# Self-attention: the second scan of the maxima moved ahead of the step's late job on TensorE

## The chip, the cores and the metric

The kernel runs on one core of one Trainium2 chip, as one launch. The core has TensorE (PE in the rows; its weight loads are PEld), VectorE (DVE), ScalarE (ACT), GpSimd (POOL) and the sync engine SP, which here only issues DMAs. The metric is the device time of one execution in microseconds; the number compared is the median over runs of the same kernel.

## The reference, cut to what matters

A block of a diffusion transformer on 4 sequences of 1024 tokens, 256 wide: a conditioned layer norm, self-attention, cross-attention to 64 context tokens, and a feed-forward layer. The change touches self-attention only, 16 heads of 64:

```python
def _attn(xq, ctx, wq, wkv, wo, bo):
    q = _heads(xq @ wq)
    k, v = jnp.split(ctx @ wkv, 2, axis=-1)
    ...
    q = _rope(q, sq, cq)
    k = _rope(k, sk, ck)
    sim = jnp.einsum('bhnd,bhmd->bhnm', q, k) * DH ** (-0.5)
    a = jax.nn.softmax(sim, axis=-1)
    o = jnp.einsum('bhnm,bhmd->bhnd', a, v)
    ...
    return o @ wo + bo
```

## The kernel before

Work goes by pairs of heads: 8 pairs in each of 4 sequences, so 32 pairs. A softmax needs the maximum of every row of scores before the exponentials, so each score is computed twice: once roughly, with the high halves of q and k alone, to find the row maxima (the **scans**), and once with the full split precision, with the maximum taken off (the **scores**).

The phase is one loop over a counter t from -2 to 32 (`run`), and each round of it has 8 steps s. In step s of round t, TensorE is handed, in this order (`body`):

1. `qk`: the 16 matmuls of the scores of pair t for this step, in the four banks `scores` (L918, and L922 which takes the maximum off);
2. `scan(t, u, s, 0)`: the first scan of the step, two matmuls (one for each head) in the two banks `tops` (L901), for pair t + 1 (in step 0 still for pair t);
3. in steps 1, 2 and 7 an **early job**: `rows` (four transposes, L862, rounds 1 to 12 only) or `sum` (L888);
4. `pv`: probabilities times values of the step before, into `o_ps` (L936);
5. a **late job**, one in every step: a quarter of the q and k projections of pair t + 2 (`proj`, L838, steps 0, 2, 3, 4), a transpose of the row maxima (`turn`, L883, steps 1 and 5), or half of a value projection (`v`, L854, steps 6 and 7). Every job writes the single bank `work`;
6. `scan(t, u, s, 1)`: the second scan of the step.

The lists of the jobs are written out by hand. An entry names the kind, its part, and how many pairs it is ahead of t; it is left out where that pair does not exist (no `proj` and `v` from round 30 on).

```python
jobs = (("proj", 0, 2), ("rows", 1, -1), ("turn", 1, 0), ("sum", 1, -1), ("proj", 1, 2), ("proj", 2, 2), ("proj", 3, 2),
        ("turn", 0, 1), ("v", 0, 2), ("sum", 0, 0), ("v", 1, 2))
early = {1: 1, 2: 3, 7: 9}
late = {0: 0, 1: 2, 2: 4, 3: 5, 4: 6, 5: 7, 6: 8, 7: 10}
```

A scan writes `tops` whole, so it waits until VectorE has reduced the scan before it (`top`, L1084, which writes `maxima`). Only the first 14 scans of pair 0, in round -1, alternate between `scores` and `tops`, since no scores are computed yet. VectorE's order in a step is `top` of the first scan; one longer operation in some steps (`low` L1111, `rope_add` L1107, `normalise` L1121); `top` of the second scan; then, where the late job was a `proj`, `rope_cos` (L1101), and after a `turn`, `negated` (L1096). ScalarE copies a projection out of `work` (`rows`, L971) before `rope_cos` reads the bank, and has `exp` (L965) at the head of every step. GpSimd adds up the probabilities (L1241) and multiplies by the sines (L1219).

The three shapes in which TensorE is used show in the rows: scans, scores and L922 are `64*128` (two heads side by side in the rows of the array), `pv` and `sum` are `128*64` (two heads side by side in its columns), `proj`, `v`, `turn` and `rows` are `128*128`.

Of the kernel before, what the change touches and what calls it, by code (L numbers as in the profile page):

```python
# [53 lines left out]
def after(eng, counter, r, n):  # L54

    eng.wait_ge(counter.sem, counter.at(r, n))  # L56


def done(eng, counter, r, n):

    if not isinstance(r, int) or counter.at(r, n) > counter.start:
        after(eng, counter, r, n)
# [530 lines left out]
def phase_self_attention(nc, io, keep, sem, o_dram, wqk_split, wv_split, ahead):  # L593

    with ExitStack() as ctx:
# [89 lines left out]
        def work_read(eng, t, n):  # L685

            while True:
                t, n = (t, n - 1) if n else (t - 1, len(jobs) - 1)
                if t < -2:
                    return  # L690
                kind, i, ahead = jobs[n]
                if here(kind, t + ahead) and (kind != "proj" or t + ahead):
                    break
            after(eng, {"proj": s_cos, "v": s_vread, "turn": s_neg, "sum": s_sread, "rows": s_mod}[kind], t + ahead, i + 1)
# [7 lines left out]
        def scan_bank(p, n):  # L702

            return scores[:, 0] if p == 0 and n < first_scans and n % 2 else tops[:]

        def max_job(t, s, second):

            return (t, 2 * KT - 2 + second) if s == 0 else (t + 1, 2 * (s - 1) + second)
# [6 lines left out]
        with nc.Block() as block:  # L715
# [107 lines left out]
            def _(pe):  # L823
                def projection(i, p):
                    zz, hf = i // 2, i % 2
                    if i == 0 and p and p % HP == 0:
                        after(pe, s_mod, 4 * (p // HP) - 1, 3)
                        after(pe, s_xlo, 4 * (p // HP) - 1, 1)
                    if i == 0 and split(p):
                        after(pe, s_qkhi, p, 1)  # L830
                        after(pe, s_qklo, p, 1)
                    elif i == 0:
                        after(pe, s_wqk, p - HP, 2)
                    steps = [(w, x, k) for k in range(KD)
                             for w, x in split_products(wqk_hi, wqk_lo, keep.xt_hi, keep.xt_lo)]
                    first = (p // HP) * N + hf * HALF
                    for m, (w, x, k) in enumerate(steps):
                        mm = nc.tensor.matmul(proj_bank(p, i), w[:, k, zz], x[:, k, first:first + HALF], start=(m == 0),  # L838
                                              stop=(m == len(steps) - 1))
                    mm.then_inc(s_proj.sem, 1)  # L840

                def values(i, p):
                    g = p // 2
                    if i == 0 and p % 2 == 0 and split(p):
                        after(pe, s_vhi, g, 1)
                        after(pe, s_vlo, g, 1)
                    elif i == 0 and p % 2 == 0:
                        after(pe, s_wv, g - HP // 2, 2)
                    for c in range(2):
                        first = (p // HP) * N + (4 * (p % 2) + 2 * i + c) * P  # L850
                        steps = [(x, w, k) for k in range(KD)
                                 for x, w in split_products(keep.xt_hi, keep.xt_lo, wv_hi, wv_lo)]
                        for m, (x, w, k) in enumerate(steps):
                            mm = nc.tensor.matmul(work[:, 2 * c * P:2 * (c + 1) * P], x[:, k, first:first + P], w[:, k],  # L854
                                                  start=(m == 0), stop=(m == len(steps) - 1))
                    mm.then_inc(s_vproj.sem, 1)

                def turn_rows(c):
                    after(pe, s_xn, c, 2)
                    for k in range(KD):  # L860
                        for j in range(2):
                            mm = nc.tensor.transpose(work[:, k * CHUNK + j * P:k * CHUNK + (j + 1) * P],  # L862
                                                     xn[:, j, k * P:(k + 1) * P], keep.ident[:])
                    mm.then_inc(s_turned.sem, 1)

                def job(t, n):
                    kind, i, ahead = jobs[n]
                    p = t + ahead
                    if not here(kind, p):
                        return  # L870
                    if kind == "proj" and p == 0:
                        projection(i, p)
                        return
                    work_read(pe, t, n)
                    if kind == "proj":
                        projection(i, p)
                    elif kind == "v":
                        values(i, p)
                    elif kind == "rows":
                        turn_rows(p)  # L880
                    elif kind == "turn":
                        after(pe, s_comb, p, i + 1)
                        nc.tensor.transpose(work[:, 0:P], row_max[i][:].rearrange("p h a -> p (h a)"), keep.ident[:]) \  # L883
                          .then_inc(s_turn.sem, 1)
                    else:
                        after(pe, s_acc, p, added[4 * i + 3])
                        for h in range(2):
                            mm = nc.tensor.matmul(work[head[h]], ones[:], sums[i][:, h], start=True, stop=True)  # L888
                        mm.then_inc(s_sum.sem, 1)

                def scan(t, u, s, second):
                    p, n = max_job(t, s, second)
                    if not real(p):
                        return
                    pu = u if s == 0 else 1 - u
                    if n == 0:
                        after(pe, s_hi, p, 2)
                    done(pe, s_mread, p, n - 1 if p == 0 and 0 < n < first_scans else n)
                    qt, j = n // 2, n % 2
                    for h in range(2):  # L900
                        mm = nc.tensor.matmul(scan_bank(p, n)[:, h], q_hi[pu][head[h], qt * P:(qt + 1) * P], k_hi[pu][head[h], half(j)],  # L901
                                              start=True, stop=True)
                    mm.then_inc(s_max.sem, 1)
# [21 lines left out]
                def pv(t, u, s):  # L925
                    hf, kp = s // 4, s % 4
                    after(pe, s_exp, t, s + 1)
                    if s == 0:
                        after(pe, s_vread, t - t % 2 + 1, 2)
                    if kp == 0:  # L930
                        done(pe, s_oraw, t, hf)
                    tokens = v[(t // 2) % 2]
                    for j in range(2):
                        for h in range(2):
                            dims = slice((t % 2) * P + h * DH, (t % 2) * P + (h + 1) * DH)
                            mm = nc.tensor.matmul(o_ps[head[h]], tokens[:, 2 * kp + j, dims], probs[s % 2][:, j, h],  # L936
                                                  start=(s % 4 == 0 and j == 0), stop=(s % 4 == 3 and j == 1))
                    mm.then_inc(s_pv.sem, 1)

                def body(t, u):  # L940
                    for s in range(STEPS):
                        if real(t):
                            qk(t, u, s)
                        scan(t, u, s, 0)
                        if s in early:
                            job(t, early[s])
                        if s and real(t):
                            pv(t, u, s - 1)
                        if s == 0 and real(t - 1):
                            pv(t - 1, 1 - u, STEPS - 1)  # L950
                        job(t, late[s])
                        scan(t, u, s, 1)

                pe.wait_ge(s_const, n_const)
                run(body)

            @block.scalar
# [1013 lines left out]
```

## Time and profile before

| | |
|---|---|
| runs | 2343.37, 2338.8, 2332.1 us |
| median | 2338.8 us |
| profiled execution, its own time | 2332.91 us |
| its span, first to last instruction | 2331.0 us |
| TensorE busy | 2179.4 us, 93% |
| GpSimd, VectorE, ScalarE busy | 73%, 67%, 48% |

The profile is of one execution, and the sum is made on it; its own time lies 5.9 us below the median, and 1.9 us above its span. Matmuls are pipelined, so the busy time of one (0.39 us, say) is longer than the distance from its start to that of the next; what a matmul takes from TensorE's time is read from the starts. A matmul of the profile's form `x2` is the two matmuls of the two heads, which start within a few nanoseconds of each other; `pv` shows as `x8`, since each of its four is recorded twice.

### The profile page before, as it was taken

The numbers are of one execution on the slowest core, as the hardware profiler recorded it, in microseconds if no ns is written. First come the engines' busy times: TensorE is split into PE (matmuls) and PEld (weight loads), VectorE is DVE, ScalarE is ACT, GpSimd is POOL, SyncE is SP. The second block draws the span as 40 slices with busy tenths as digits, with TensorE's granted clock in tenths as the row PEclk, the third lists the DMA queues.
The fourth block names the chain that finished last, engine by engine and source line by source line (L and its number), as shares of the span: only waits on it lengthen the run. The fifth ranks groups of instructions, "written<-read, shape, count | busy, mean of one in ns | idle before, by whom it ended". The sixth has DMA issues, their size and how long they took to land. (4 is left out here: it accounts for less than half of the span.)

```text
span 2331.0 us, 35084 instructions
## 1 busy us (share of the span) xinstructions
PE 2179.4 (93%) x13356; PEld 1447.6 (62%) x13356; DVE 1564.3 (67%) x1764; ACT 1122.7 (48%) x1155; POOL 1700.2 (73%) x767
## 2 busy tenths in 40 slices
PE   6699999999999999999999999997696999597998
PEld 4455555555555555555555555553695888597887
DVE  4578788777777666666666666671695999496322
ACT  3255554555455444544444444443343656345544
POOL 2388988888898889888988898897256999253111
PEclk9799999999999999999999999998898999798999
DMA  4311222122221121112111211111643454541000
GB/s 152 120 54 63 85 68 79 54 69 64 74 69 47 65 74 64 55 56 83 56 54 65 73 64 55 56 38 38 219 171 120 166 182 166 185 162 36 19 27 27
DMA packets 127800, 196.56 MB, mean 84 GB/s; under 512 B 36848, under 2 KB 91888, under 8 KB 123312
## 3 DMA queue, kind: packets, MB, share of 16 engines
q1 hardware_dynamic: 127664, 194.71, 24.6%
q8 instruction: 90, 1.47, 0.3%
q14 instruction: 46, 0.38, 0.1%
HBM read 95.57 MB, written 47.71 MB: 61 GB/s over the span
## 5 line engine op out<-in xcount | busy, mean ns | idle before, releaser
L1241 POOL TENSOR_TENSOR sums<-sums,probs 128x1024 f32<-128x1024 f32 x384 | 992.2, 2584 | 172.2 <-ACT probs L965 148.9
L1084 DVE TENSOR_REDUCE maxima<-tops 128x2 f32<-128x1024 f32 x505 | 618.9, 1225 | 420.5 <-PE tops L901 416.8
L965 ACT ACTIVATE probs<-scores 128x2048 f32<-128x2048 f32 x256 | 480.5, 1877 | 496.4 <-PE scores L922 476.1
L936 PE MATMUL o_ps<-probs,v_tokens 128*64 128x512 f32 x2048 | 493.3, 602 | 0.0
L936 PEld LDWEIGHTS o_ps<-probs,v_tokens 128*64 128x64 f32 x2048 | 129.9, 136 | 248.8 <-issue 248.3
L901 PE MATMUL tops<-k_hi,q_hi 64*128 64x512 f32 x1010 | 228.2, 448 | 11.3 <-DVE maxima L1084 9.4
L918 PE MATMUL scores<-q_hi,k_hi 64*128 64x512 f32 x1024 | 202.7, 392 | 1.8 <-DVE maxima L1084 1.3
L918 PE MATMUL scores<-q_hi,k_lo 64*128 64x512 f32 x1024 | 202.3, 391 | 0.0
L918 PE MATMUL scores<-q_lo,k_hi 64*128 64x512 f32 x1024 | 201.7, 390 | 0.0
L1236 POOL TENSOR_TENSOR sums<-probs 128x1024 f32<-128x1024 f32 x64 | 158.6, 2478 | 11.4 <-ACT probs L965 11.4
L922 PE MATMUL scores<-neg_max,fold_ones 64*128 64x512 f32 x1024 | 160.3, 390 | 0.0
L901 PEld LDWEIGHTS tops<-k_hi,q_hi 64*128 64x128 f32 x1010 | 95.4, 185 | 91.9 <-issue 44.1
L1772 POOL TENSOR_TENSOR ff_x_bias<-x_rows,ff_bias 128x256 f32<-128x256 f32 x32 | 27.8, 900 | 156.5 <-DVE ff_out_sb L1852 150.4
L1843 DVE TENSOR_TENSOR ff_h_lo<-ff_hidden,ff_h_hi 128x512 fp32r<-128x512 f32 x64 | 44.3, 692 | 130.6 <-ACT ff_h_hi L1788 130.6
L838 PE MATMUL work<-xt_hi,wqk_hi 128*128 128x512 f32 x248 | 111.2, 448 | 6.8 <-DVE wqk_lo L1125 3.4
L838 PEld LDWEIGHTS work<-xt_hi,wqk_hi 128*128 128x128 f32 x248 | 46.8, 189 | 110.5 <-issue 77.4
L922 PEld LDWEIGHTS scores<-neg_max,fold_ones 64*128 64x128 f32 x1024 | 97.0, 185 | 21.5
L918 PEld LDWEIGHTS scores<-q_lo,k_hi 64*128 64x128 f32 x1024 | 96.7, 185 | 21.9
L918 PEld LDWEIGHTS scores<-q_hi,k_lo 64*128 64x128 f32 x1024 | 96.4, 184 | 22.1
L918 PEld LDWEIGHTS scores<-q_hi,k_hi 64*128 64x128 f32 x1024 | 96.9, 185 | 17.9 <-ACT probs L965 3.8
L1219 POOL TENSOR_TENSOR k_rotated<-k_rotated,first_sin 128x1024 f32<-128x1024 f32 x32 | 103.6, 3237 | 4.7 <-DMA k_rotated<-k_rows 4.7
L1386 PE MATMUL po_acc<-po_w_hi,po_o_hi 128*128 128x256 f32 x256 | 73.7, 288 | 29.0 <-ACT po_o_hi L1359 29.0
(216 smaller groups left out, 4792.3 us busy)
## 6 DMA issues: line engine op xcount, KB each, us to landing
q_rotated<-q_rows SPq DMA_DIRECT2D x64, 256.0 KB, 2.3
k_rotated<-k_rows SPq DMA_DIRECT2D x64, 256.0 KB, 2.5
divisor<-inv_d SPq DMA_DIRECT2D x64, 256.0 KB, 3.8
o_self<-o_raw SPq DMA_DIRECT2D x32, 512.0 KB, 2.9
po_o_raw<-o_self SPq DMA_DIRECT2D x16, 1024.0 KB, 4.8
ca_q_swapped<-ca_q_rows SPq DMA_DIRECT2D x64, 256.0 KB, 2.3
o_cross<-ca_o_sb SPq DMA_DIRECT2D x32, 512.0 KB, 3.1
pc_o_raw<-o_cross SPq DMA_DIRECT2D x16, 1024.0 KB, 4.8
```

What stands on the lines that cost most here:

```text
L838: mm = nc.tensor.matmul(proj_bank(p, i), w[:, k, zz], x[:, k, first:first + HALF], start=(m == 0), stop=(m == len(steps) - 1))
L901: mm = nc.tensor.matmul(scan_bank(p, n)[:, h], q_hi[pu][head[h], qt * P:(qt + 1) * P], k_hi[pu][head[h], half(j)], start=True, stop=True)
L918: nc.tensor.matmul(scores[:, j, h], k[head[h], keys], q[head[h], half(hf)], start=(m == 0), stop=False)
L922: mm = nc.tensor.matmul(scores[:, j, h], fold[head[h]], neg[hf][head[h]], start=False, stop=True)
L936: mm = nc.tensor.matmul(o_ps[head[h]], tokens[:, 2 * kp + j, dims], probs[s % 2][:, j, h], start=(s % 4 == 0 and j == 0), stop=(s % 4 == 3 ...
L965: nc.scalar.activation(probs[s % 2][:], scores[:], ACT.Exp, scale=SCALE).then_inc(s_exp.sem, 1)
L1084: nc.vector.tensor_reduce(maxima[:, qt // 4, j, :, qt % 4:qt % 4 + 1], scan_bank(p, n), AX.X, ALU.max) \
L1219: nc.gpsimd.tensor_tensor(z_rot[n][:], z_rot[n][:], sin[:], ALU.mult).then_inc(s_sin.sem, 1)
L1236: nc.gpsimd.tensor_tensor(sums[hf][:], probs[s % 2][:, 0], probs[s % 2][:, 1], ALU.add) \
L1241: nc.gpsimd.tensor_tensor(sums[hf][:], sums[hf][:], probs[s % 2][:, j], ALU.add) \
L1386: mm = nc.tensor.matmul(acc[c][:, j], o[:, h, j * P:(j + 1) * P], w[:, h], start=(n == 0), stop=(n == len(steps) - 1))
L1843: nc.vector.tensor_tensor(h_lo[:, i % ring], hidden[:, i % ring], as_f32(h_hi[:, i % ring]), ALU.subtract).then_inc(s_lo.sem, 1)
```

## The change

In TensorE's program of each step the second scan stands ahead of the late job instead of behind it. Nothing else in the program of any engine is moved.

```diff
@@ -948,8 +948,8 @@
                             pv(t, u, s - 1)
                         if s == 0 and real(t - 1):
                             pv(t - 1, 1 - u, STEPS - 1)
+                        scan(t, u, s, 1)
                         job(t, late[s])
-                        scan(t, u, s, 1)
 
                 pe.wait_ge(s_const, n_const)
                 run(body)
```

On TensorE, a step of the full loop whose late job is a quarter of a projection. Before, from the step's first scan to the first scores of the next step:

```order
L901 MATMUL tops<-k_hi0,q_hi0 128x512 x2
L936 MATMUL o_ps<-probs1,v_tokens0 64x512 x4
L838 MATMUL work<-xt_hi,wqk_hi 128x512
...
L838 MATMUL work<-xt_hi,wqk_lo 128x512
L901 MATMUL tops<-k_hi0,q_hi0 128x512 x2
L918 MATMUL scores<-q_hi1,k_hi1 128x512 x2
```

And with the change:

```order
L901 MATMUL tops<-k_hi0,q_hi0 128x512 x2
L936 MATMUL o_ps<-probs1,v_tokens0 64x512 x4
L901 MATMUL tops<-k_hi0,q_hi0 128x512 x2
L838 MATMUL work<-xt_hi,wqk_hi 128x512
...
L838 MATMUL work<-xt_hi,wqk_lo 128x512
L918 MATMUL scores<-q_hi1,k_hi1 128x512 x2
```

The second scan has moved up past the six matmuls of the job; it stands now between `pv` and the job, and the job stands directly ahead of the next step's scores. In the steps of `v` (12 matmuls) and of `turn` (one transpose) it is the same.

In round -1, on TensorE, there are neither scores nor `pv` yet; the first scans alternate between the two places. Before, one step and the start of the next:

```order
L901 MATMUL tops<-k_hi0,q_hi0 128x512 x2
L838 MATMUL work<-xt_hi,wqk_hi 128x512
...
L838 MATMUL work<-xt_hi,wqk_lo 128x512
L901 MATMUL scores<-k_hi0,q_hi0 128x512 x2
L901 MATMUL tops<-k_hi0,q_hi0 128x512 x2
```

With the change:

```order
L901 MATMUL tops<-k_hi0,q_hi0 128x512 x2
L901 MATMUL scores<-k_hi0,q_hi0 128x512 x2
L838 MATMUL work<-xt_hi,wqk_hi 128x512
...
L838 MATMUL work<-xt_hi,wqk_lo 128x512
L901 MATMUL tops<-k_hi0,q_hi0 128x512 x2
```

Here the two scans stood together before (around the end of a step), and stand together now (within the step), with one job between them and the next two. VectorE, ScalarE, GpSimd and SP have the same instructions in the same order before and after.

## Rows read from the trace of the kernel before

**Rows 1.** The page: span, and busy time by engine.

```profile
span 2331.0 us, 35084 instructions
...
PE 2179.4 (93%) x13356; PEld 1447.6 (62%) x13356; DVE 1564.3 (67%) x1764; ACT 1122.7 (48%) x1155; POOL 1700.2 (73%) x767
```

**Rows 2.** Stretches of time: busy us by engine, granted clock, DMA.

```profile
core 0: us, PE busy (x) PEld busy (x) DVE busy (x) ACT busy (x) POOL busy (x), PEclk, DMA share, GB/s
84.00:115.00 31.00, 20.85 (x72) 12.78 (x71) 20.86 (x22) 5.99 (x9) 11.82 (x6) 0.64 0.12 48
...
650.00:1500.00 850.00, 849.61 (x5120) 478.21 (x5118) 572.14 (x552) 415.95 (x373) 751.19 (x292) 1.00 0.19 63
```

**Rows 3.** Waits of TensorE: for whom, us in total, times, longest.

```profile
PE tops L901 <- DVE maxima L1084: 9.4, 9, 1.9
...
PE work L883 <- ACT n_y L1005: 2.4, 12, 0.2
```

**Rows 4.** Timeline, a step with a projection: start, us, engine, instruction.

```profile
1002.35 0.40 PE L901 MATMUL tops<-k_hi,q_hi 64*128 64x512 f32 x2
...
1002.67 1.94 PE L936 MATMUL o_ps<-probs,v_tokens 128*64 128x512 f32 x8
...
1004.54 0.19 PEld L838 LDWEIGHTS work<-xt_hi,wqk_hi 128*128 128x128 f32 x1 [0.81 <-issue]
1004.54 0.50 PE L838 MATMUL work<-xt_hi,wqk_hi 128*128 128x512 f32 x1
1004.65 0.19 PEld L838 LDWEIGHTS work<-xt_lo,wqk_hi 128*128 128x128 f32 x1
...
1004.88 0.39 PE L838 MATMUL work<-xt_lo,wqk_hi 128*128 128x512 f32 x1
1004.88 0.19 PEld L838 LDWEIGHTS work<-xt_hi,wqk_lo 128*128 128x128 f32 x1
...
1005.78 0.39 PE L838 MATMUL work<-xt_hi,wqk_lo 128*128 128x512 f32 x1
...
1006.10 0.50 PE L901 MATMUL tops<-k_hi,q_hi 64*128 64x512 f32 x2
...
1006.21 0.60 ACT L971 ACTIVATE k_rows<-work 128x512 f32<-128x512 f32 x1 [0.95 <-PE work L838]
1006.44 0.40 PE L918 MATMUL scores<-q_hi,k_hi 64*128 64x512 f32 x2
```

**Rows 5.** Timeline, the step after it, whose late job is a turn.

```profile
1007.78 0.68 DVE L1101 TENSOR_TENSOR k_cos<-work,first_cos 128x512 f32<-128x512 f32 x1
1007.83 0.62 PE L922 MATMUL scores<-neg_max,fold_ones 64*128 64x512 f32 x4
...
1008.29 0.40 PE L901 MATMUL tops<-k_hi,q_hi 64*128 64x512 f32 x2
...
1008.62 1.94 PE L936 MATMUL o_ps<-probs,v_tokens 128*64 128x512 f32 x8
1008.73 1.23 DVE L1084 TENSOR_REDUCE maxima<-tops 128x2 f32<-128x1024 f32 x1 [0.19 <-PE tops L901]
...
1010.48 0.33 PE L883 MATMUL work<-ident_sb,row_max 128*128 128x128 f32 x1
...
1010.74 0.50 PE L901 MATMUL tops<-k_hi,q_hi 64*128 64x512 f32 x2
```

**Rows 6.** Timeline, an earlier step that also has the early job rows.

```profile
656.47 1.94 PE L936 MATMUL o_ps<-probs,v_tokens 128*64 128x512 f32 x8
...
658.60 0.33 PE L883 MATMUL work<-ident_sb,row_max 128*128 128x128 f32 x1 [0.20 <-ACT n_y L1005]
```

**Rows 7.** Timeline of round -1, from a second scan to the next job.

```profile
96.40 0.50 PE L901 MATMUL scores<-k_hi,q_hi 64*128 64x512 f32 x2
...
96.94 1.23 DVE L1084 TENSOR_REDUCE maxima<-scores 128x2 f32<-128x1024 f32 x1 [1.04 <-PE scores L901]
...
98.82 0.50 PE L838 MATMUL work<-xt_hi,wqk_hi 128*128 128x512 f32 x1 [1.69 <-DVE k_cos L1101]
```

## The prediction

> **What bounds the kernel now.** I read the page first, for who is busy: TensorE 93% of the span, the next engine, GpSimd, 73% [rows 1]. That share is over all phases, so next comes the view of stretches. In the 850 us of regular rounds TensorE is busy for 849.61 us, at a granted clock of 1.00, which is its upper level of 2.4 GHz, while GpSimd, the busiest of the rest, has 751.19 [rows 2]. There TensorE sets the pace: what its instruction stream gains or loses shows in the time, and an earlier scan is worth something only where TensorE waits for what follows from it. The view of its waits says how much that could be: the scans wait for VectorE's reduction 9 times in the whole run, 9.4 us together, and the `turn` waits 12 times for ScalarE [rows 3]. There is hardly a wait to save, so the question is what the new order costs TensorE by itself. That is read from the timeline, by the distances from start to start.
>
> **What a step costs, by its starts.** In a run of one shape two paired matmuls take 0.23 us: from the four of L922 at 1007.83 to the scan at 1008.29 are 0.46 us for two pairs [rows 5]. The job's matmuls stand (1005.78 - 1004.88) / 4 = 0.225 us apart [rows 4]. Two distances are longer.
> - From the last matmul of one shape to the first of another: job to second scan 1006.10 - 1005.78 = 0.32, first scan to `pv` 1002.67 - 1002.35 = 0.32 [rows 4]. That is 0.09 to 0.10 over the regular distance, as if the array had to run empty first.
> - From the first matmul of a shape to the next of the same shape: in the job 1004.88 - 1004.54 = 0.34, from the second scan to the scores 1006.44 - 1006.10 = 0.34 [rows 4]. That is 0.11 over. The row of the loads says why: at a change of shape the load starts with its own matmul (both at 1004.54), and the second load follows at 1004.65, 0.11 us late; within a shape a load starts with the matmul ahead of it (1004.88 and 1004.88) [rows 4]. At a change the load is not covered.
>
> So one change of shape takes 0.095 + 0.11 = about 0.20 us. The `turn` shows that both parts add up for a group that stands alone between two changes: its transpose has 128 columns, a quarter of 0.225 = 0.056, and 0.056 + 0.095 + 0.11 = 0.26, which is what stands there (1010.48 to 1010.74) [rows 5].
>
> **The change part by part.** Nothing is added or removed, and only TensorE's order changes, no DMA and no other queue. Count the changes of shape in a step. Before: scan to `pv`, `pv` to job, job to second scan; the second scan and the scores behind it have one shape. After: scan to `pv`, `pv` to second scan, second scan to job, job to scores. Four instead of three: **+0.20 us a step**. By pieces, for a projection: the lone scan takes 0.23 + 0.095 + 0.11 = 0.43 up to the job, where it took 0.34 up to the scores, and the first scores take 0.11 more: 0.43 - 0.34 + 0.11 = 0.20. `pv` to its successor and the job itself keep their distances. The trace shows no pair of 512 columns alone between two changes; the bounds are 0.32 for it (a scan that is not first of its shape, 1002.35 to 1002.67 [rows 4]) and 0.43, so a step costs between 0.09 and 0.20. I take the upper one, since the `turn`, which does stand alone, fits the full sum.
>
> How many steps: rounds 1 to 29 have 8 steps with a late job, 232. Round 30 has only its two `turn`s, 2. Round 0 has 7: its step 0 has no `pv`, and there both orders change shape twice. Together 241, times 0.20 = **+48.2 us**.
>
> What comes back:
> - The `turn` in the rounds with `rows`: it stands 658.60 - 656.47 = 2.13 us behind the start of `pv`, against 1010.48 - 1008.62 = 1.86 without [rows 5, 6], so it loses 0.27 us to ScalarE, 12 times [rows 3]. The scan that now goes ahead of it takes 0.43 and covers this: **-3.2**.
> - Steps in which VectorE is late with a maximum anyway: 9 waits, of which I take 8 in the full loop. TensorE's extra 0.20 comes out of the wait: **-1.6**; at most the 9.4 us of all waits, at least nothing.
> - Round -1. The job there follows the second scan by 98.82 - 96.40 = 2.42 us: the scan's reduction, begun at 96.94, stands ahead of `rope_cos` on VectorE, and the next job waits for that [rows 7]. With the scan issued first, the reduction runs under the job, and the next job waits for ScalarE's copy and `rope_cos` alone. Behind the start of the job's last matmul that is 0.43 + 0.60 + 0.68 = 1.71 and a few hundredths, where it was 0.32 + 2.42 = 2.74 [rows 4, 5, 7]. VectorE's own work limits the gain: two reductions and a cosine, 2 x 1.23 + 0.68 = 3.14 us a step, and the clock in this stretch averages 0.64 [rows 2]. At most 1.0 us in each of four steps, at least nothing: **-2**.
>
> Sum: 48.2 - 3.2 - 1.6 - 2 = **+41 us**. The profiled execution would go from 2332.9 to 2374; from the median of the runs, 5.9 us higher, 2338.8 + 41 = 2380.
>
> **Where the order could hurt others.** A second scan waits for VectorE's reduction of the first. Before, a whole job stood between them, except at a `turn`. After, the second scan is due where the `turn` stands, 1010.48; the reduction ends at 1008.73 + 1.23 = 1009.96, 0.52 us ahead [rows 5]. So all steps get the slack that only the `turn`'s had, and it is enough as long as the reduction starts on time. Ahead of it stands `rope_cos` of the late job, which ends later now: ScalarE starts 0.43 us after the job's last matmul starts and takes 0.60 [rows 4], the cosine 0.68 [rows 5], so about 1.75 us after that matmul. The next first scan starts 0.32 + 8 x 0.23 + 0.11 = 2.27 after it, its reduction 0.44 later at 2.71 (1008.29 to 1008.73 [rows 5]). About 1 us is left.
>
> **The rivals.**
> - *The load is covered, only the emptying remains.* Within a shape a load does go ahead under the matmul before it [rows 4]; were the job's first load to do so under the scan, a step would lose 0.09 instead of 0.20: 241 x 0.09 = 22, less the same 7, +15, 2354. Against it: at every change in the rows the load starts with its matmul [rows 4]. The Trainium skill, TensorE: Matmul & The Clock Gate, Part 2 on the weight load, says that TensorE pulls loads ahead of matmuls in flight where the row groups don't conflict or the load goes to the background buffer; by that rule 2354 would be right, and the trace agrees with it within a shape only. The Trainium skill, TensorEngine Tiling, under Key Properties of the tiling modes, says that a change of mode (not just of tile) drains TensorE; by that rule the 0.09 at least is lost, and the rows show such a gap at each change. 5%.
> - *No cost (the other side: not slower).* The gaps could belong to the waits at the head of each group and not to its shape; the groups that show a gap do begin with an instruction that waits for a semaphore. Then the number of waits a step is the same after, and only the 7 us come back: 2332, within 0.5%. It decides if the scan behind scores, which waits too, shows a gap; it shows none (0.23 [rows 5]), and the job's second matmul, which waits for nothing, shows 0.11 [rows 4]. 4%.
> - *TensorE waits for VectorE at the second scan.* If the cosines start a reduction more than 0.52 us late, the four projection steps of 30 rounds pay: at 0.3 us each, 36 us on top, 2416. The 1 us left speaks against it, as does VectorE's load of 572 in 850 us [rows 2]. 6%.
>
> **How the numbers follow.** The forecast, 2380, has 85%. Its own range: a change of shape at 0.18 to 0.21 us (-5 to +2), the give-back between nothing and three times what I take of the small waits (+7 to -7), and the runs of one kernel, which lie within 6 us of their median: 2366 to 2392. That leaves out the rivals, 15% together, and a little of its own ends. Less than 0.5%, or 12 us, can't be told from no change here: faster 1%, within 0.5% 5%, slower 94%.
>
> **What would show it.** In the changed kernel's timeline: `pv` to second scan as `pv` to job before (1.87); second scan to job 0.43; the first scores to the next 0.34; steps of a projection at 6.1 to 6.2 us, where they were 5.94 (1002.35 to 1008.29); still no wait at L901 in the regular rounds, and TensorE as dense as before, with the same number of instructions. The prediction is wrong if the lone scan takes 0.32 us (2354), or if waits of L901 for L1084 appear in hundreds.

## The result, and the profile after

| | before | changed |
|---|---|---|
| runs, us | 2343.37, 2338.8, 2332.1, 2338.3, 2350.42 | 2385.85, 2369.0, 2366.46, 2372.06, 2366.45 |
| median | 2338.8 | 2369.0 |
| ratio, 95% interval | | 1.0133 [1.0091, 1.0174] |
| profiled execution | 2332.91 | 2385.85 |
| span of it | 2331.0 | 2383.9 |

The changed kernel is 30 us slower by the medians; +41 and 2380 were predicted. By the two profiled executions it is 53 us slower, since of the changed kernel the profile happened to fall on the longest of its runs. Both differences, 30 and 53, have to be explained.

The page of the changed kernel, its span and busy times (as [rows 1]):

```profile
span 2383.9 us, 35084 instructions
...
PE 2230.3 (94%) x13356; PEld 1445.6 (61%) x13356; DVE 1579.1 (66%) x1764; ACT 1123.3 (47%) x1155; POOL 1699.9 (71%) x767
```

TensorE has the same number of instructions and is busy 51 us longer, while GpSimd and ScalarE have the times they had. The same stretch of 850 us as in [rows 2]:

```profile
650.00:1500.00 850.00, 848.43 (x4937) 460.26 (x4935) 549.77 (x531) 400.04 (x359) 724.99 (x281) 1.00 0.18 60
```

TensorE is still busy nearly all the time, 848.43 of the 850 us, at a granted clock of 1.00, and gets 4937 matmuls done where it did 5120. Hardly anything is waited for; the same stream takes longer. The timeline of a step with a projection, and then of one with a turn (as [rows 4, 5]), shows where:

```profile
1009.89 0.39 PE L901 MATMUL tops<-k_hi,q_hi 64*128 64x512 f32 x2
...
1010.21 1.94 PE L936 MATMUL o_ps<-probs,v_tokens 128*64 128x512 f32 x8
...
1012.08 0.50 PE L901 MATMUL tops<-k_hi,q_hi 64*128 64x512 f32 x2
...
1012.51 0.19 PEld L838 LDWEIGHTS work<-xt_hi,wqk_hi 128*128 128x128 f32 x1 [0.24 <-issue]
1012.51 0.50 PE L838 MATMUL work<-xt_hi,wqk_hi 128*128 128x512 f32 x1
1012.62 0.19 PEld L838 LDWEIGHTS work<-xt_lo,wqk_hi 128*128 128x128 f32 x1
...
1013.77 0.40 PE L838 MATMUL work<-xt_hi,wqk_lo 128*128 128x512 f32 x1
...
1014.10 0.50 PE L918 MATMUL scores<-q_hi,k_hi 64*128 64x512 f32 x2
...
1014.44 0.39 PE L918 MATMUL scores<-q_lo,k_hi 64*128 64x512 f32 x2
...
1016.06 0.40 PE L901 MATMUL tops<-k_hi,q_hi 64*128 64x512 f32 x2
...
1016.39 1.94 PE L936 MATMUL o_ps<-probs,v_tokens 128*64 128x512 f32 x8
...
1016.50 1.23 DVE L1084 TENSOR_REDUCE maxima<-tops 128x2 f32<-128x1024 f32 x1 [0.90 <-PE tops L901]
...
1018.25 0.50 PE L901 MATMUL tops<-k_hi,q_hi 64*128 64x512 f32 x2
...
1018.69 0.33 PE L883 MATMUL work<-ident_sb,row_max 128*128 128x128 f32 x1
```

`pv` to its successor takes 1.87 us as before. The scan that now stands alone takes 1012.51 - 1012.08 = 0.43 us up to the job, the job's first load starts with its matmul and not under the scan, and the first scores take 1014.44 - 1014.10 = 0.34. The step takes 1016.06 - 1009.89 = 6.17 us, where it took 5.94 [rows 4]. VectorE is in time: its reduction ends at 1016.50 + 1.23 = 1017.73, and the second scan comes at 1018.25, 0.52 us later.

From the first scores of one round to those of the next it is 48.49 us in each of rounds 13 to 29, where it was 46.81: 1.68 us, or 8 times 0.21. Seventeen such rounds make 28.6 of the 53 us between the two profiled executions. The other rounds, 0 to 12 and 30, add 27.4; the start up to the first scores is 5.1 us shorter, and what follows the loop is 2.0 us longer. Waits of TensorE in the changed kernel (as [rows 3]):

```profile
PE tops L901 <- DVE maxima L1084: 16.8, 13, 1.5
...
PE work L883 <- DVE row_max L1089: 0.5, 1, 0.5
```

The `turn`'s 12 waits for ScalarE are gone, as predicted. But the scans wait 16.8 us for VectorE where they waited 9.4, and I had counted on less. Seven of the 13 waits are in step 5 of rounds 1, 5 and 7 to 11. The timeline of round 6 of the same execution, which has no such wait (the two rows at 442), and of round 8, which has one:

```profile
442.00 0.68 DVE L1153 TENSOR_TENSOR xt_lo<-n_y,xt_hi 128x512 fp32r<-128x512 f32 x1
...
442.02 2.92 POOL L1236 TENSOR_TENSOR sums<-probs 128x1024 f32<-128x1024 f32 x1
...
539.89 2.38 POOL L1219 TENSOR_TENSOR q_rotated<-q_rotated,first_sin 128x1024 f32<-128x1024 f32 x1
540.17 2.13 DVE L1148 SCALAR_TENSOR_TENSOR n_shift<-n_moments,n_rstd 128x2 f32<-128x2 f32 x1
...
542.22 2.97 DVE L1153 TENSOR_TENSOR xt_lo<-n_y,xt_hi 128x512 fp32r<-128x512 f32 x1
...
542.25 2.40 POOL L1236 TENSOR_TENSOR sums<-probs 128x1024 f32<-128x1024 f32 x1
...
545.12 1.21 DVE L1084 TENSOR_REDUCE maxima<-tops 128x2 f32<-128x1024 f32 x1
...
546.38 0.50 PE L901 MATMUL tops<-k_hi,q_hi 64*128 64x512 f32 x2 [1.46 <-DVE maxima L1084]
```

VectorE's subtraction and GpSimd's addition start within 0.03 us of each other, and one of them pays: in round 6 GpSimd (2.92 us in place of 2.40), in round 8 VectorE (2.97 in place of 0.68). Behind the stretched subtraction the reduction ends at 546.33, and the next first scan waits for it. Such a round takes 51.13 us where round 6 takes 49.09, so about 2.05 us each, 14.4 us for the seven. In the profile of before three of twelve subtractions were stretched, those of rounds 5, 9 and 12, and behind the first two a scan waited. (In round 12 the subtraction is stretched in the changed kernel too, 2.66 us, and no scan waits for it.)

That the two start together is no accident. Ahead of the subtraction VectorE has `n_shift` (L1148), two elements a partition, and in round 8 it takes 2.13 us; in round 2 of before, where GpSimd's instruction ended 0.24 us after its start, it took 0.25. It seems to wait GpSimd's instruction out: L1219 ends at 542.27, `n_shift` at 542.30. So the subtraction and GpSimd's next addition become due at the same moment.

### The profile page after: what moved, and what is told of

It reads as the page before. It is cut to its first block and busy times, and to the rows that moved or that the text cites. A ratio compares the mean times of both kernels' runs of the same rounds, so it can differ in the third digit from the quotient of the medians.

```text
span 2383.9 us, 35084 instructions
## 1 busy us (share of the span) xinstructions
PE 2230.3 (94%) x13356; PEld 1445.6 (61%) x13356; DVE 1579.1 (66%) x1764; ACT 1123.3 (47%) x1155; POOL 1699.9 (71%) x767
## 5 line engine op out<-in xcount | busy, mean ns | idle before, releaser
L901 PE MATMUL tops<-k_hi,q_hi 64*128 64x512 f32 x1010 | 230.0, 452 | 17.3 <-DVE maxima L1084 16.8
L918 PE MATMUL scores<-q_hi,k_hi 64*128 64x512 f32 x1024 | 227.7, 441 | 3.5 <-DVE maxima L1084 3.0
L1219 POOL TENSOR_TENSOR k_rotated<-k_rotated,first_sin 128x1024 f32<-128x1024 f32 x32 | 98.1, 3066 | 5.0 <-DMA k_rotated<-k_rows 5.0
L978 ACT ACTIVATE v_tokens<-work 128x512 f32<-128x512 f32 x64 | 38.4, 600 | 129.0 <-PE work L854 129.0
```

Source lines behind the costliest of these rows:

```text
L918: nc.tensor.matmul(scores[:, j, h], k[head[h], keys], q[head[h], half(hf)], start=(m == 0), stop=False)
L1219: nc.gpsimd.tensor_tensor(z_rot[n][:], z_rot[n][:], sin[:], ALU.mult).then_inc(s_sin.sem, 1)
```

## The experiments

All kernels but the unchanged ones differ from before or from the changed kernel by the few lines shown, or by several of these edits together. Ratios are to runs of before on the same chip; several chips were used, and the median of before differed between them, from 2325.8 to 2338.8.

**The changed kernel again**, unchanged, for its time and a second profile.

> The changed kernel once more, as it is. Theory of the steps: every step of the full loop whose late job is a projection takes 6.17 us, a lone scan 0.43 us to the job, the first scores 0.34, so the regular rounds take 48.49 us against 46.81, and the median lies 25 to 45 us above that of the kernel before. Theory of the spread: the first profiled execution (2385.85) lay 17 us above the median of its five runs because in 7 rounds VectorE's subtraction xt_lo (L1153) met GpSimd's addition (L1236) and took 2.97 us in place of 0.68, and the next first scan waited about 2.05 us each; an execution with N such rounds should take about 2371.5 + 2.05 N us. Rival: the 17 us lie in the phases outside the loop (start, projections, feed forward); then N is again about 7 in an execution of 2369.

Median 2368.95 against 2325.79 of before on this chip: +43.2 us, ratio 1.0195 [1.018, 1.021]. In the regular rounds every step has the expected length (6.17 with a projection, 4.85 with a turn, a round 48.49). The profiled execution took 2366.42 us and has no stretched subtraction that TensorE waits for; its waits:

```profile
PE tops L901 <- DVE maxima L1084: 6.0, 5, 1.5
```

So the cost of the steps stands, and 15.2 of the 19.4 us between the two profiled executions of one kernel lie between the first scores of round 0 and round 31, 14.4 of them in those seven rounds. The phases behind the loop differ by nothing (755.7 us in both), the start by 4.2 us.

**The scan in the middle of the job.** Two changes of shape more than before in 180 steps:

```diff
+ if m == 3 and between:      # projection(): ahead of its fourth matmul
+     between()
...
+ if c and between:           # values(): ahead of its second half
+     between()
...
-                        job(t, late[s])
-                        scan(t, u, s, 1)
+                        kind, i, ahead = jobs[late[s]]
+                        if t >= 0 and kind in ("proj", "v") and here(kind, t + ahead):
+                            job(t, late[s], lambda: scan(t, u, s, 1))
+                        else:
+                            job(t, late[s])
+                            scan(t, u, s, 1)
```

> The order of before, but in rounds 0 to 29 the second scan stands in the middle of the late job where that is a projection (after 3 of 6 matmuls) or a value projection (after 6 of 12); the steps with a turn are as before. Theory of the shapes: each of these 180 steps has two more changes of shape than before, 0.41 us, so +74 us, about 2410 (up to 2425 with stretched subtractions), a projection step 6.35 us where it was 5.94. Rival, VectorE: the scan has half a job more time than in the changed kernel, so a cost that came from TensorE waiting for the reduction would be smaller than there, below +30, about 2355. Rival, only the emptying of the array counts (0.095 a change): +34, about 2373.

2395.46 against 2325.79: +69.7 us, ratio 1.0302 [1.0281, 1.0323]; the shapes had said +74, the rivals +34 and less than +30. The timeline around such a scan, in a value projection:

```profile
1011.01 0.28 PE L858 MATMUL work<-wv_hi,xt_lo 128*128 128x256 f32 x1
1011.22 0.49 PE L905 MATMUL tops<-k_hi,q_hi 64*128 64x512 f32 x2
1011.64 0.39 PE L858 MATMUL work<-wv_hi,xt_hi 128*128 128x256 f32 x1
1011.86 0.28 PE L858 MATMUL work<-wv_lo,xt_hi 128*128 128x256 f32 x1
```

The lone scan takes 0.42 us, the matmul ahead of it 0.21 and that behind it 0.22, where the matmuls of this job stand 0.12 apart. A regular round takes 49.23 us, 2.42 more than before for 12 more changes, 0.20 each. Here the scan has half a job more of time behind the first scan than in the changed kernel, and costs more: VectorE is not the cause.

**The scan ahead of the job only at a turn.**

```diff
+                        ahead_of_job = t >= 0 and jobs[late[s]][0] == "turn"
+                        if ahead_of_job:
+                            scan(t, u, s, 1)
                         job(t, late[s])
-                        scan(t, u, s, 1)
+                        if not ahead_of_job:
+                            scan(t, u, s, 1)
```

> The second scan ahead of the late job only where that is a turn (steps 1 and 5, from round 0 on), behind it everywhere else. Theory of the shapes: 62 steps with one more change, 62 x 0.205 = +12.7, less 12 x 0.27 where the turn waited for ScalarE, about +9.5 us, ratio about 1.004; a turn step without rows 4.85 us and the step as a whole round 46.81 + 0.41 = 47.22. Rival, only the emptying counts: 62 x 0.095 - 3 = +3, ratio 1.001. Rival, VectorE: here too the second scan has 0.52 us less behind the first than it had, waits of the scans for the maxima grow by more than 5 us.

Ratio 1.0038 [1.0025, 1.0051] (+9 us), a regular round 47.24 us, 0.43 more than before for two changes. The scans wait 5.9 us for VectorE's maxima, less than the 9.4 of before, so VectorE is not the cause here either. So 62, 241 and 360 more changes of shape gave about +9, +30 to +43 and +70 us.

**A wait without a change of shape.**

```diff
+                        if m == 3 and p > 2:         # projection(): in the middle
+                            pe.wait_ge(s_const, n_const)
...
+                        if c and p > 2:              # values(): ahead of its second half
+                            pe.wait_ge(s_const, n_const)
```

> The order of before, with one more wait for a semaphore that has long had its value in the middle of every projection and value projection from pair 3 on: a wait without a change of shape. Theory of the shapes: the two matmuls around the wait stand 0.23 us apart as the others do (0.12 in the value projection), nothing is lost, ratio 1.000. Rival, the gaps belong to the waits at the head of a group: 0.10 to 0.20 us in each of about 174 steps, +17 to +35 us, ratio 1.007 to 1.015.

Ratio 0.9997 [0.9985, 1.0009]. The fourth matmul of the projection is the one that waits:

```profile
1006.77 0.39 PE L840 MATMUL work<-xt_lo,wqk_hi 128*128 128x512 f32 x1
1007.00 0.40 PE L840 MATMUL work<-xt_hi,wqk_lo 128*128 128x512 f32 x1
1007.24 0.39 PE L840 MATMUL work<-xt_hi,wqk_hi 128*128 128x512 f32 x1
1007.46 0.40 PE L840 MATMUL work<-xt_lo,wqk_hi 128*128 128x512 f32 x1
```

It starts 0.24 us behind the one ahead of it, where the others stand 0.22 to 0.23 apart. The gaps are the shape's and not the wait's, and the rival on the other side falls.

The profile fell on the longest execution of this kernel, 2342.23 us, 15.6 above its median. Five of its rounds have a stretched subtraction with a scan that waits for it; by the lengths of the rounds, these five and two that follow lose 16.8 us. That is a first sign that the stretched rounds make the long executions of the order of before.

**Job and product change places**, the scan stays last.

```diff
+                        job(t, late[s])
                         if s and real(t):
                             pv(t, u, s - 1)
                         if s == 0 and real(t - 1):
                             pv(t - 1, 1 - u, STEPS - 1)
-                        job(t, late[s])
                         scan(t, u, s, 1)
```

> The second scan stays last in the step, behind the late job, but the late job and the product of probabilities and values change places: job, product, scan. Theory of the shapes: in 5 of 8 steps the number of changes of shape is that of before (scan to job, job to product, product to scan), no cost; in steps 2 and 7 the early job sum has the product's shape and is now parted from it, one change more, 58 steps x 0.205 = +12; in step 1 of 12 rounds the transposes rows and turn now stand together, one change less, -2.5. Together about +10, 2342 to 2355. Rival, VectorE: the scan stands as far behind the first one as before, so no cost at all, 2339. Rival, it is not the number of shapes that counts but that the order departs from the tuned one: about as slow as the changed kernel, 2369.

2455.98 against 2325.79, +130 us, ratio 1.0566 [1.055, 1.0582]: none of the expectations. Where only the order of the shapes changed, in the steps with a projection and no early job, nothing was lost: 5.97 to 5.98 us, where before has 5.93 to 5.98. But `pv` had stood between an early job and the late one, and both write the one bank `work`. The waits, and step 2 in the timeline:

```profile
PE work L854 <- ACT divisor L985: 36.7, 30, 1.2
PE work L838 <- ACT divisor L985: 35.4, 29, 1.2
...
PE work L883 <- ACT n_y L1005: 19.8, 12, 1.7
```

```profile
1017.92 1.08 PE L888 MATMUL work<-sums,ones 128*64 128x512 f32 x4
...
1019.58 0.59 ACT L985 ACTIVATE divisor<-work 128x512 f32<-128x512 f32 x1
...
1020.22 0.50 PE L838 MATMUL work<-xt_hi,wqk_hi 128*128 128x512 f32 x1 [1.22 <-ACT divisor L985]
```

The projection waits until ScalarE has copied the sums out. These three waits make 92 us, where before has 2.4 of them; the rest of the 130 was not followed up. What this kernel shows is what `pv` covered; for the shapes only its projection steps count.

**The stretched subtraction taken away, in the changed kernel.** VectorE's `low_rows` goes to the end of its step 7.

```diff
-                        if s == 4 and here("rows", t - 1):
-                            low_rows(t - 1)
...
+                        if s == 7 and here("rows", t - 1):
+                            low_rows(t - 1)
```

> The changed kernel, with VectorE's subtraction xt_lo (low_rows, L1153) moved from step 4, where it stands ahead of the reduction of the second scan, to the end of step 7 of the same round. Theory of the spread: no first scan of step 5 waits any more in rounds 5 to 12, steps 5 and 6 of these rounds take 4.85 and 6.22 us, and the spread between executions gets smaller; the profiled execution takes 2365 to 2374 us, the median 2363 to 2371. In rounds 1 to 4, where step 7 of VectorE is full already, up to 2 us each may be lost. Rival: the spread comes from elsewhere; then executions above 2380 remain.

Median 2371.23, ratio 1.0193 [1.0179, 1.0208], and 2375.4 for the profiled execution, both just above the forecast. No run was above 2375.4, but of the unchanged changed kernel on this chip none was above 2373.4 either. So it did not tell the theory from its rival: the chip showed no long run to take away. Rounds 2 to 5 lost 0.5 us each.

**Before again**, unchanged.

> The kernel before, unchanged, for a second profile of it. No difference to the runs of before, ratio 1.000 within 0.3%. Theory of the spread (the rounds in which the subtraction xt_lo takes 2.97 us because GpSimd's addition starts with it): the first profiled execution of before had 2 such rounds, which cost 6.8 us; without them the 31 regular rounds up to round 31 take 1455 us where they took 1462. Rival: the difference between executions lies outside the loop, and the loop takes 1462 again.

Ratio 1.0013 [1.0003, 1.0023] for one and the same kernel, which says what these intervals are worth at a tenth of a per cent. The profile, of the longest of its runs (2335.2 us), has three rounds that TensorE loses time in, 2.28, 3.83 and 3.75 us. From the first scores to the last, the loop takes 1496.7 us here and 1492.8 in the first profile; less the lost 9.9 and 5.9 us it is 1486.8 in both. What varies in the loop is those rounds. The two that lose more also have a lower clock behind the wait: in step 5 of rounds 10 and 11 the granted clock averages 0.79, so it is at its lower level (1.2 GHz) for a part of the step; in round 8 it stays at 1.00.

**The stretched subtraction taken away, in before**, with the same edit.

> The order of before on TensorE, with VectorE's subtraction xt_lo (low_rows) moved from step 4 to the end of step 7. Three profiles of this order had 2, 3 and 5 rounds in which xt_lo takes 2.97 us and TensorE then loses 2 to 4 us. Theory of the spread: no such round is left (steps 5 of rounds 1 to 12 all take 4.64 us), the spread between executions gets smaller, and the median falls by about 2 to 4 times 2.5 us, 5 to 10 us, ratio 0.996 to 0.998. Rival: the subtraction makes VectorE late for the next round's first reduction, step 0 gets longer than 5.94 by up to 1 us in 12 rounds, ratio 1.000 to 1.005.

2323.17 against 2333.56, ratio 0.9958 [0.994, 0.9976]. Twelve runs lie between 2320.9 and 2329.4, where 23 of before on this chip lie between 2324.9 and 2346.5. Step 5 takes 4.64 to 4.65 us in all rounds with `rows`. The instruction itself did not get faster; the view of line L1153, durations least, median, most:

```profile
L1153 DVE TENSOR_TENSOR xt_lo<-n_y,xt_hi x12: 1722/2594/2596, 203.7 to 730.4; 128x512 fp32r<-128x512 f32 x12
```

It is stretched every time now, and nobody waits for it. Of this pair (before, and before with the subtraction moved) the times and the profile bear the theory of the spread out, though no profile of before was taken on this chip; which way a round falls in a given execution stays open.

**The scan ahead of the job in round -1 only.**

```diff
+                        if t < 0:
+                            scan(t, u, s, 1)
                         job(t, late[s])
-                        scan(t, u, s, 1)
+                        if t >= 0:
+                            scan(t, u, s, 1)
```

> The second scan ahead of the late job only in round -1, where the next job waits for the cosine behind the scan's reduction; from round 0 on the order of before. Theory: the stretch from the first scan to the first scores takes 26.7 us, as in the changed kernel, where it took 29.2 before; 2 to 3 us faster than before, ratio 0.999, at the edge of what these runs tell apart. Rival: the order of the later rounds shifts against GpSimd and the gain is lost in a stretched subtraction; no gain.

Ratio 0.9989 [0.9979, 0.9999]. From the first scan to the first scores it takes 26.0 us, where the two profiles of before have 29.2 and 28.0. Over all profiles of this case it is 27.3 to 29.2 us in the seven with the old order of round -1 and 25.3 to 26.7 in the seven with the new one. The sign and size fit; the interval of the times hardly excludes no change.

**Three moves together**: the last two edits, and `low_qk` behind the second reduction in step 7.

> The same, and two more moves: the second scan ahead of the late job in round -1 only (worth 2.5 us by itself), and in rounds 0 to 4 VectorE's low_qk behind the reduction of the second scan in step 7, not ahead of it, so that the first scan of step 0 no longer waits 0.88 us (4 rounds, -3.5). Expected if the gains add up: 10 to 16 us below before, ratio 0.993 to 0.996. Rival: the moved low_qk makes the projection of the next round wait for its weights, up to 1 us in 4 rounds; then about as before_late_low.

Ratio 0.9995 [0.9978, 1.0012]. VectorE at the end of step 7 and the start of the next round:

```profile
306.91 2.58 DVE L1128 TENSOR_TENSOR wqk_lo<-first_wqk_raw,wqk_hi 128x512 fp32r<-128x512 f32 x1
...
309.41 2.87 DVE L1156 TENSOR_TENSOR xt_lo<-n_y,xt_hi 128x512 fp32r<-128x512 f32 x1
...
312.20 1.21 DVE L1087 TENSOR_REDUCE maxima<-tops 128x2 f32<-128x1024 f32 x1
...
313.46 0.66 PE L901 MATMUL tops<-k_hi,q_hi 64*128 64x512 f32 x2 [2.22 <-DVE maxima L1087]
```

Both subtractions stand in one row now, both are stretched, and the reduction behind them is late; the move of `low_qk` costs 2.8 to 3.0 us in each of rounds 2 to 5 (51.4 to 51.6 us, against 48.5 to 48.6 with the other two moves alone), and that takes back most of what those gave. Of it, 1.6 us are the longer wait of the first scan (2.22 us, where it was 0.6); in the 7.5 us behind the wait the granted clock averages 0.77, and TensorE is slower. My rival had a projection wait for its weights; what happened was this other wait.

**The two moves that gained, together.**

> The order of before with the two moves that gained: xt_lo at the end of VectorE's step 7, and in round -1 only the second scan ahead of the late job. If they add up: ratio 0.996 less 0.001, 0.994 to 0.996, and no step 5 of rounds 1 to 12 longer than 4.64 us. Rival: only one of them shows, 0.996 to 0.999.

2321.24 against 2336.54, ratio 0.9928 [0.9903, 0.9953]: faster than both kernels of this case, and a little more than forecast. No step 5 of rounds 1 to 12 takes more than 4.65 us. But the profiled execution (2324.47 us) shows hardly anything left of the gain of round -1: from the first scan to the first scores it takes 25.9 us, and then step 0 of round 0 takes 6.82 us where before has 4.22, at a granted clock of 0.57 in place of 1.00.

**The changed kernel a third time.**

> The changed kernel a third time, for one more pair of a time and a count N of the rounds in which xt_lo takes 2.97 us. Two pairs are there: N = 7 (with a waiting first scan) and 2385.85 us, N = 0 and 2366.42. Theory of the spread: the profiled execution takes 2366 + 2.05 N us within 6 us (starts differ by some us). Median 38 to 48 us above before on the same chip.

Median +34.0 us, ratio 1.0128 [1.0083, 1.0172], below the 38 to 48 us that I expected. The profiled execution has N = 0 and took 2375.4 us, not 2366. Against the second profile 6.0 us are in the start (first scores at 112.1 us, not 106.1) and 3.5 in round 0; from round 1 on the two agree within 0.1 us up to the last round. The 3.5 us are the clock: step 0 of round 0 takes 9.11 us at a granted clock of 0.50 (1.2 GHz), where the second profile has 5.70 us at 1.00; just before, TensorE had waited 2.96 us for the last maxima. The wait alone does not decide it: the first profile has one of 3.0 us there and stays at 1.00. So the stretched rounds are not the whole spread between executions.

## Why the prediction was right, point by point

- **One more change of shape in a step, 0.20 us: right**, and nearly all that the change costs in the loop. Measured: 0.43 us for the lone scan, 0.34 for the first scores, 0.21 a step, which makes 50.6 us for 241 steps where I had 48.2. The additive reading of the `turn` held; the lower bound (0.32) and the rival with a covered load (2354) fall with the row at 1012.51. The Trainium skill, TensorEngine Tiling, Key Properties, says that a change of mode drains TensorE; the trace agrees, and 0.11 us of uncovered load come on top of the 0.095.
- **The `turn`'s waits, -3.2: right.** No wait for ScalarE is left; step 1 of these rounds takes 5.43 us where it took 5.49, which is 0.21 - 0.27.
- **Waits for VectorE, -1.6: mis-sized, and with a wrong sign in the first profile.** I let the extra 0.20 us come out of waits that I took for fixed. In an execution without stretched rounds about -0.6 is left for it, and this is a difference: rounds 2 to 5 and 30 give back some 3 us, and rounds 0 and 1 cost 2.4 us beyond their changes of shape. In round 1 the first scan waits 1.42 us in the second profile of the changed kernel, because VectorE's `wqk_lo` (L1125) at the end of round 0 takes 2.55 us; in the profile of before it takes 0.68 and no scan waits there. In the longest execution, the first that was profiled, seven rounds went the other way, +14.4, against two rounds and +5.9 before. Neither L1125 nor L1153 is in the list of VectorE's longer operations that stands ahead of the prediction. That VectorE's L1153 had lengths of 0.68 and 2.97 us was there to be seen in the trace of before, and I read the mean alone.
- **Round -1, -2: right**, 29.2 to 26.7 us, -2.5; -2.7 by the second profiles (28.0 to 25.3).
- **The sum.** Without stretched rounds the loop, first scores to last, takes 1533.6 us where it took 1486.8: +46.8, and 43.4 were predicted for it. Less 2.5 in round -1 this is +44, as the second chip has it (+43.2). On the other two chips it was +30.2 and +34.0: the medians of the changed kernel agree on all three (2369.0, 2369.0, 2370.5), those of before don't (2338.8, 2325.8, 2336.5). On one chip the move of the subtraction took 10 us off before, and its long runs; that the stretched rounds make the difference between these chips too fits this, and so do three profiled executions in the order of before: less what their stretched rounds lost, they are 2332.9 - 5.9 = 2327.0, 2335.2 - 9.9 = 2325.3 and, with the added waits, 2342.2 - 16.8 = 2325.4 us, which is where the low median lies. It is not shown, since no profile of before from the chips with the high medians, other than the first, was taken.
- **The number, 2380: 11 us too high.** The sum was made on rows, and +44 by the rows bears it out; but I added it to a median that, if the above is so, held stretched rounds, which the median of the changed kernel hardly does. That 2369.0 still lies in my range, 3 us above its lower end, is in part luck. The range has two slips: the runs lay within 6.7 us of their median and not 6, and -7 for the give-back is not three times all of the 6.8 us, which would be -14.
- **VectorE late at the second scan (6%): not seen** in any regular round; the 0.52 us of slack at a turn are there to the hundredth.

## What to carry to other kernels

Count the changes of array shape along TensorE's order before moving anything in it, and price one from two rows: the last matmul of one shape to the first of the next, and the first to the second. An instruction that shares the shape of both neighbours adds no change where it stands; the same instruction between two of another shape adds two. And where a cover is moved, ask which bank it covered: `pv` between two jobs was worth more than any shape.

## What the hardware showed unexpectedly

Two instructions of VectorE and GpSimd that start within 0.03 us of each other don't share: one runs at its own speed and the other waits it out (0.68 and 2.92 us, or 2.97 and 2.40). By the records VectorE's start was the earlier one in both cases, 442.00 before 442.02 and 542.22 before 542.25, so the record's start does not tell who wins. The Trainium skill, SBUF — State Buffer, SBUF: two separate sides, says that the port pair which both use is an exclusive lock, held for the whole instruction by whichever starts first; the durations agree to within 0.2 us (0.68 + 2.40 = 3.08), and who was first the recorded starts don't show. In one execution of the changed kernel VectorE lost in five rounds running (7 to 11), in the next it won in all of these, and in the second profile of before it lost in rounds 8, 10 and 11 and won in 9. What decides it is open; a program can be 14 us longer in one execution than in another with no instruction changed.
